# Soft mixture of experts in a four-layer gated decoder: dispatch and combine written out as one schedule of row tiles

## The chip, the cores and the metric

One core of a Trainium2 chip (trn2) runs the whole program in one launch. Times are microseconds of device time; the time of the kernel is the median of its runs. The engines are named as in the profile: PE is TensorE's matmuls, PEld its weight loads, DVE is VectorE, ACT is ScalarE, POOL is GpSimd, SP is SyncE, which here only issues DMAs.

## The reference

Four layers, each a gated cross-attention and a gated feed-forward block, over x of shape (8, 512, 256) in float32. The change touches one block, the feed-forward of the second layer, a soft mixture of 64 experts with 32 slots each:

```python
# _L1_ffn_ref(x, phi_w, phi_b, expert_w, expert_b); x is the layer-normalised row
logits = (einsum('tzd,ed->tze', x, phi_w) + phi_b).reshape(t, z, n, p)   # n = 64 experts, p = 32 slots
D = softmax(logits, axis=3)              # over the slots of an expert
C = softmax(logits, axis=2)              # over the experts of a slot
X_tilde = einsum('tznp,tzd->npd', D, x)  # dispatch: summed over all 8 * 512 rows
X_tilde = tanh(layernorm(clip(X_tilde, -33000.0, 65000.0)))
Y_tilde = einsum('npd,ndH->npH', X_tilde, expert_w) + expert_b[:, None, :]
Y = einsum('tznp,npH->tzH', C, Y_tilde)  # combine
# outside: x = x + tanh(g_ffn[1]) * Y
```

## The kernel before

The program keeps the whole activation X in SBUF (8 batches of 4 row tiles of 128 rows by 256) and runs ten stages one after the other, each in its own block, with all engines meeting between them (`Shared.release`). The stage of interest is `soft_moe_stage` (L1834); it has three blocks.

**Dispatch** (names `l1a_`, L1877 to L2103). The 2048 logits of a row tile are four groups of 512. The accumulator of X_tilde for half of the slots fills four PSUM banks, so the rows are gone through twice, once for each half; a tile of this stage is 128 rows by 512 logits, 8 to a batch and half, 128 in all. PE turns the normalised rows of a batch into columns (L2050), DVE splits them into a high part XH and a low part XL (L1872, L1873), and PE makes the logits of a tile from three products for each half of the depth, plus a bias product (`split_products` L1379, L1868). DVE takes the maximum of each expert's slots (L1951) and subtracts it (L1953), ACT takes the exponential (L2013), DVE sums and inverts (L1961, L1962), POOL multiplies (L2031), and PE accumulates (L2095). PE's logits run LEAD = 3 tiles ahead of its accumulation. All engines loop over pairs of batches. The layer norm of the next batch (L57 to L99: four moments, four aggregations, a chain of 19 steps on 128 x 4 elements, four normalisations) is cut into six pieces that DVE puts between two tiles (L1996), once in each half. Between the halves the pipeline runs empty: DVE waits for the accumulator and copies it to XS (L2005), then normalises batch 0 afresh, and only then PE starts again (L2070).

Ahead of the first tile DVE splits the bias row into three bf16 rows (L1931 to L1933, each over one row of 2048), and phi into high and low parts (ACT L2017, DVE L1937).

**Experts** (names `l1b_`). Four turns of 16 experts; in each turn SP loads expert weights in four DMAs of 1 MB (L2126) and 16 small bias rows (L2134, L2144). In the first turn the weight loads are issued ahead of the bias loads. DVE adds the bias (L2163).

**Combine** (names `l1c_`, L2193 to L2384). For each of the 32 row tiles: four logit groups in four banks, the maximum over the experts of a slot (L2244, L2246), the subtraction (L2249), exponentials of two halves (L2310), a sum over 2048 (L2257) and its inverse (L2258), one product on POOL (L2294), 16 transposes (L2359) with copies by ACT (L2315), 16 products with XS (L2367), and the addition to X (L2282). The statistics are computed a third time, in pieces between the tiles (L2275). PE makes the logits of tile t and then the output of tile t-1; after the last tile all engines go through one more set of logits and weights, for the zero rows behind X.

A wait in a chain of DVE steps is written out: `link` counts a step and waits for it at once, `settle` waits for all steps so far.

## Time and profile before

| | us |
|---|---|
| median of 3 runs | 6021.31 (6020.09 to 6023.7) |
| the profiled execution, its own time | 6013.37 |
| its span | 6011.6 |
| PE busy | 5234.0 (87%) |
| DVE busy | 4019.5 (67%) |
| ACT busy | 2018.3 (34%) |
| POOL busy | 1362.7 (23%) |
| dispatch, from its first instruction to the first of the next block | 2088.6 to 2742.8 |
| experts | 2742.8 to 2820.3 |
| combine | 2820.3 to 3455.0 |

Times such as 2088.6 are positions in the span. The three blocks follow each other and nothing of another stage overlaps them, so a microsecond less in one of them is one less in the whole. A window's line of the profile gives for each engine how much of the window it was busy and how many instructions it ran, and the TensorE clock that was granted, as a share of 2.4 GHz. A matmul's end is modelled, so its pace is better read from the starts of neighbouring groups than from their durations.

### The profile page before, as it was taken

To read this page: it belongs to the slowest core of one execution; us is meant where nothing else is said; L and a number is where in the kernel's file an instruction comes from. 1 tells how busy PE (TensorE), PEld (TensorE's weight loads), DVE (VectorE), ACT (ScalarE), POOL (GpSimd) and SP (SyncE) were. 2 spreads that over 40 slices of the span, in tenths; PEclk is the share of its full clock that TensorE was granted. 3 is DMA by queue.
4 is the path that set the end of the run, shared out by engine and by line. 5 is a ranking of instruction groups with operands and counts; after the bars stand their busy time and mean duration, and the time that the engine had idled before them with its cause. 6 is when DMAs were issued, how large, how long until landed. Compare 5 with 4: busy or idle time off the path is not lost. (4 is left out here: it accounts for less than half of the span.)

```text
span 6011.6 us, 76283 instructions
## 1 busy us (share of the span) xinstructions
PE 5234.0 (87%) x26566; PEld 3079.6 (51%) x26696; DVE 4019.5 (67%) x8857; ACT 2018.3 (34%) x2528; POOL 1362.7 (23%) x765
## 2 busy tenths in 40 slices
PE   5999999987999878785888869999699989997887
PEld 2444444433444456563766633333488863433776
DVE  6666666545777677776777765555577676666777
ACT  1333333332433311110222225445444426665222
POOL 2555555520444312220222211111000011110000
PEclk9999999998999989897999979999899989998998
DMA  1000000000000000004000000000100000000000
GB/s 57 8 4 4 4 4 1 1 5 22 8 8 8 15 1 1 1 1 126 0 0 0 0 32 8 4 8 1 48 0 0 0 16 11 8 4 27 0 0 28
DMA packets 74480, 70.97 MB, mean 12 GB/s; under 512 B 12146, under 2 KB 69555, under 8 KB 73971
## 3 DMA queue, kind: packets, MB, share of 16 engines
q1 hardware_dynamic: 74228, 67.78, 3.6%
q8 instruction: 138, 2.26, 0.2%
q14 instruction: 114, 0.93, 0.1%
HBM read 63.57 MB, written 4.19 MB: 11 GB/s over the span
## 5 line engine op out<-in xcount | busy, mean ns | idle before, releaser
L397 POOL TENSOR_TENSOR l0x_SU<-l0x_SU,l0x_PT 128x1024 f32<-128x1024 f32 x192 | 458.6, 2389 | 186.5 <-ACT l0x_PT L531 170.2
L641 DVE TENSOR_REDUCE l0x_mpart<-l0x_d 128x1 f32<-128x512 f32 x512 | 328.7, 684 | 250.4 <-PE l0x_d L445 240.0
L1116 DVE CUSTOM_DVE_ANT_0 l2x_masked_scores<-l2x_d,l2x_mbn 128x512 bf16<-128x512 f32 x512 | 329.0, 688 | 145.3 <-PE l2x_d L934 143.6
L531 ACT ACTIVATE l0x_PT<-l0x_a 128x1024 f32<-128x1024 f32 x256 | 262.1, 1024 | 481.7 <-PE l0x_a L466 481.7
L1018 ACT ACTIVATE l2x_PT<-l2x_a 128x1024 f32<-128x1024 f32 x256 | 262.4, 1025 | 349.0 <-PE l2x_a L950 348.5
L1119 DVE TENSOR_REDUCE l3x_negm<-l3x_d 128x1 bf16<-128x512 f32 x512 | 325.3, 686 | 73.4 <-PE l3x_d L934 67.3
L1018 ACT ACTIVATE l3x_PT<-l3x_a 128x1024 f32<-128x1024 f32 x256 | 261.6, 1025 | 207.5 <-PE l3x_a L950 206.2
L2367 PE MATMUL l1c_d<-l1f_XS,l1c_CT 128*128 128x256 f32 x1024 | 257.3, 402 | 58.5 <-DVEq L1874 39.4
L477 PE MATMUL l0x_o<-l0x_PT,l0x_V 128*64 128x512 f32 x1024 | 286.1, 639 | 0.0
L2294 POOL TENSOR_TENSOR l1c_CW<-l1c_LC,l1c_r 128x2048 f32<-128x2048 f32 x33 | 152.0, 4607 | 560.5 <-DVE l1c_r L2258 560.5
L2095 PE MATMUL l1a_acc<-l1a_XN,l1a_DW 128*128 128x256 f32 x1024 | 251.4, 390 | 22.9 <-POOL l1a_DW L2031 19.4
L2013 ACT ACTIVATE l1a_LC<-l1a_LC 128x512 f32<-128x512 f32 x134 | 84.6, 632 | 553.9 <-DVEq L1956 553.9
L2031 POOL TENSOR_TENSOR l1a_DW<-l1a_LC,l1a_r 128x512 f32<-128x512 f32 x134 | 140.9, 1052 | 532.7 <-DVE l1a_r L1962 528.1
L2367 PEld LDWEIGHTS l1c_d<-l1f_XS,l1c_CT 128*128 128x128 f32 x1024 | 197.9, 201 | 93.3 <-issue 41.6
L638 DVE TENSOR_REDUCE l1x_negm<-l1x_d 128x1 bf16<-128x512 f32 x256 | 164.3, 686 | 104.9 <-PE l1x_d L445 95.1
L2095 PEld LDWEIGHTS l1a_acc<-l1a_XN,l1a_DW 128*128 128x128 f32 x1024 | 199.4, 196 | 50.2 <-POOL l1a_DW L2031 25.7
L1379 PE MATMUL l2f_d<-l2f_w2h,l2f_HH 128*128 128x256 f32 x768 | 217.1, 283 | 6.5 <-DVEq L1474 5.3
L1379 PE MATMUL l2f_d<-l2f_w2h,l2f_HL 128*128 128x256 f32 x768 | 215.6, 281 | 0.0
L1379 PE MATMUL l2f_d<-l2f_w2l,l2f_HH 128*128 128x256 f32 x768 | 215.5, 281 | 0.0
L2315 ACT COPY l1c_CT<-l1c_a 128x512 f32<-128x512 f32 x128 | 71.9, 586 | 405.9 <-PE l1c_a L2359 404.2
L531 ACT ACTIVATE l1x_PT<-l1x_a 128x1024 f32<-128x1024 f32 x128 | 131.1, 1024 | 196.4 <-PE l1x_a L466 196.2
L1545 ACT ACTIVATE l2f_HF<-l2f_a,l2f_b 128x512 f32<-128x512 f32 x192 | 132.3, 689 | 188.1 <-PE l2f_a L1379 183.9
(540 smaller groups left out, 13409.5 us busy)
## 6 DMA issues: line engine op xcount, KB each, us to landing
l1b_EW<-in_L_expert_w SPq DMA_DIRECT2D x16, 1024.0 KB, 8.4
X<-in_x SPq DMA_DIRECT2D x1, 4096.0 KB, 14.1
l0x_CN<-in_ctx SPq DMA_DIRECT2D x8, 512.0 KB, 3.8
l1x_CN<-in_ctx SPq DMA_DIRECT2D x8, 512.0 KB, 3.9
l2x_CN<-in_ctx SPq DMA_DIRECT2D x8, 512.0 KB
l3x_CN<-in_ctx SPq DMA_DIRECT2D x8, 512.0 KB
out<-X SPq DMA_DIRECT2D x1, 4096.0 KB, 13.5
l2f_HF<-in_L_W SPq DMA_DIRECT2D x6, 512.0 KB, 4.9
```

Of the source, the lines that this page charges most:

```text
L397: nc.gpsimd.tensor_tensor(total, so_far, PT[:, u % NPT, :, :], ALU.add).then_inc(s_su, 1)
L477: last = mm(bank_o[HALF * e:HALF * (e + 1), :], V[:, b % VB, kc, h * HALF:(h + 1) * HALF], PT[:, u % NPT, e, :], start=kc == 0, stop=kc == ...
L531: nc.scalar.activation(PT[:, u % NPT, :, :], bank[:, :, :], ACT.Exp).then_inc(A.emptied, 1)
L638: nc.vector.tensor_reduce(negm[:, p % 2, qc, HALF * e:HALF * e + 1], bank, AX.X, ALU.max, negate=True).then_inc(Dv.emptied, 1)
L641: nc.vector.tensor_reduce(mpart[:, p % 2, qc, e, kh:kh + 1], bank, AX.X, ALU.max).then_inc(Dv.emptied, 1)
L1018: nc.scalar.activation(PT[:, n % NPT, :, :], bank[:, :, :], ACT.Exp).then_inc(A.emptied, 1)
L1116: nc.vector.tensor_tensor_reduce(masked_scores[:, Dv.at[step] % 3, :], bank, mbn[:, qc, :], -1.0, 3e38, ALU.add, ALU.min, least).then_inc( ...
L1119: nc.vector.tensor_reduce(least, bank, AX.X, ALU.max, negate=True).then_inc(Dv.emptied, 1)
L1379: last = pe.matmul(out, a, b, start=k == 0, stop=stop and k == len(products) - 1, skip_group_check=stop)
L2095: last = pe.matmul(acc[:, i // 2, (i % 2) * D:(i % 2) * D + D], DW[:, (u * TILES + k) % RING, j * P:(j + 1) * P], XN2[:, u, t, :], start=F ...
L2294: nc.gpsimd.tensor_tensor(CW[:, :].rearrange("p (n q) -> p n q", q=NP), LC[:, t % 2, :].rearrange("p (n q) -> p n q", q=NP), r[:, :].unsqu ...
L2367: last = pe.matmul(out[:, 0:D], CT[:, t % 2, s, :], XS[:, s, :], start=s == 0, stop=s == SC - 1)
```

## The change

Dispatch and combine are written out without loops, in one order of steps p that each engine goes through; banks are handed on by the class `Ring`, and `Patient` leaves out a wait that an earlier one already covers. The two halves of dispatch follow each other as windows 0 to 15 of 8 tiles without a break.

- The statistics of all 32 row tiles are computed at the head of dispatch (batch 0 first, then the other seven together) and kept (`mv`, `y`); only the four normalisations a batch stay in the loops, and they are made for each window and again in combine.
- Within a step DVE takes the maximum of tile p, subtracts for tile p-1, sums tile p-2 and inverts for tile p-3, so that no instruction waits for the one just in front of it. LEAD goes from 3 to 6. The high part XH is made by ACT, and XH, XL have two buffers; the normalised rows of dispatch have three.
- The accumulator is copied by ACT, bank by bank.
- The bias rows are split by POOL; phi is loaded in two DMAs.
- The first four expert loads are issued in dispatch; the other twelve stay where they were.
- In combine the output of a tile comes two tiles behind its logits (BEHIND = 2), LC has three buffers and CW two; the extra tile at the end goes.

```diff
-        XN = keep("XN", [P, T, D])
-        XH, XL = keep("XH", [P, DC, S], F32R), keep("XL", [P, DC, S], F32R)
-        st = statistics(nc, g, outer, "l1f_")
+        XH, XL = keep("XH", [P, 2, DC, S], F32R), keep("XL", [P, 2, DC, S], F32R)
+        mv, y = keep("mv", [P, B * T, 2]), keep("y", [P, B * T])
+        EW = keep("EW", [P, T, EC * DC, HO])
...
+            RING, LEAD = 4, 6
+            PER = T * 2
+            N = 2 * B * PER
+            fills = []
+            for n in range(-4, N):
+                if (n + 4) % PER == 0 and n + 4 < N:
+                    fills += [("xT", (n + 4) // PER, c) for c in range(DC)]
+                if n >= 0:
+                    fills.append(("lg", n))
+            Dv = Ring(g, [ctx.enter_context(nc.psum_tensor(f"l1a_d{i}", [P, 512], F32)) for i in range(4)], "l1a_d", fills)
...
+            def turn_at(p):
+                w = (p + 4) // PER
+                return w if (p + 4) % PER == 0 and w < 2 * B else None
 
             @block.sync
             def _(sp):
+                for c in range(DC):
+                    sp.dma_start(phi[:, c, :], dr["L1_phiT"].rearrange("(c p) n -> c p n", p=P)[c]).then_inc(s_w[c], 16)
+                sp.wait_ge(s_brow, 1)
+                for row in (0, 32, 64):
+                    sp.dma_start(brow[row:row + 1, :], dr["L1_phi_b"].rearrange("(o n) -> o n", o=1)).then_inc(s_brow, 16)
+                for t in range(T):
+                    sp.dma_start(EW[:, t, :, :], ew_rows[:, t * EC * DC:(t + 1) * EC * DC, :]).then_inc(s_ew[t], 16)
 
             @block.vector
             def _(dve):
...
+                statistics_of(0, 1)
+                normalised(0)
+                statistics_of(1, B)
                 for c in range(DC):
                     dve.wait_ge(s_phi, c + 1)
+                    ch.link(nc.vector.tensor_tensor(phi_l[:, c, :], phi[:, c, :], phi_h[:, c, :].bitcast(F32),
+                                                    ALU.subtract))
+                dve.eng.sem_inc(s_phl, 1)
+                for p in range(-4, N + 3):
+                    if (p + 7) % PER == 0 and 0 < (p + 7) // PER < 2 * B:
+                        normalised((p + 7) // PER)
+                    if 0 <= p < N:
+                        Dv.wait_filled(dve, ("lg", p))
+                        ch.step(nc.vector.tensor_reduce(m[:, p % RING, :], in_slots(Dv.bank(("lg", p))[:, :]), AX.X, ALU.max))
+                        after["max", p] = ch.n
+                    n = p - 1
+                    if 0 <= n < N:
+                        dve.wait_ge(s_v, after["max", n])
+                        if n >= RING:
+                            dve.wait_ge(s_dw, n - RING + 1)
+                        nc.vector.tensor_tensor(in_slots(LC[:, n % RING, :]), in_slots(Dv.bank(("lg", n))[:, :]),
+                                                m[:, n % RING, :].unsqueeze(2).to_broadcast([P, ngroup, NP]),
+                                                ALU.subtract).then_inc(Dv.emptied, 1)
+                    w = turn_at(p)
+                    if w is not None:
+                        for c in range(DC):
+                            dve.wait_ge(s_xh, w * DC + c + 1)
+                            nc.vector.tensor_tensor(XL[:, w % 2, c, :], Dv.bank(("xT", w, c))[:, :],
+                                                    XH[:, w % 2, c, :].bitcast(F32), ALU.subtract).then_inc(Dv.emptied, 1)
...
 
             @block.gpsimd
             def _(pool):
+                nc.gpsimd.memset(brow[:, :], 0.0).then_inc(s_brow, 1)
+                nc.gpsimd.memset(biasb[:, :], 0.0).then_inc(s_pch, 1)
+                pool.wait_ge(s_pch, 1)
+                pool.wait_ge(s_brow, 1 + 16 * 3)
+                links = 1
+                for parts in (((0, 65),), ((32, 64), (64, 65)), ((64, 65),)):
+                    for p0, p1 in parts:
+                        nc.gpsimd.tensor_copy(biasb[p0:p1, :], brow[p0:p1, :]).then_inc(s_pch, 1)
+                    links += len(parts)
+                    pool.wait_ge(s_pch, links)
+                    if parts[0][0] < 64:
+                        for p0, p1 in parts:
+                            nc.gpsimd.tensor_tensor(brow[p0:p1, :], brow[p0:p1, :], biasb[p0:p1, :],
+                                                    ALU.subtract).then_inc(s_pch, 1)
...
 
             @block.tensor
             def _(pe):
+                for p in range(-4, N + LEAD):
+                    w = turn_at(p)
+                    if w is not None:
+                        pe.wait_ge(s_xn, w + 1)
+                        for c in range(DC):
+                            step = ("xT", w, c)
+                            Dv.wait_room(pe, step)
+                            for t in range(T):
+                                last = nc.tensor.transpose(Dv.bank(step)[:, t * P:(t + 1) * P],
+                                                           XN3[:, w % 3, t, c * P:(c + 1) * P], g.ident[:, :])
+                            last.then_inc(Dv.filled, 1)
+                    if 0 <= p < N:
+                        step = ("lg", p)
+                        w, k = p // PER, p % PER
+                        pe.wait_ge(s_phl, 1)
+                        pe.wait_ge(s_bias, 1)
+                        Dv.wait_emptied(pe, ("xT", w, DC - 1))
+                        Dv.wait_room(pe, step)
+                        logits_of(nc.tensor, Dv.bank(step)[:, :], XH[:, w % 2, :, :], XL[:, w % 2, :, :], k // 2,
+                                  w // B * 2 + k % 2).then_inc(Dv.filled, 1)
+                    n = p - LEAD
+                    if n >= 0:
...
-                for t in range(T):
-                    load(ew_rows[:, t * EC * DC:(t + 1) * EC * DC, :], t)
...
+                for p in range(-1, N + BEHIND):
+                    b = turn_at(p)
+                    if b is not None:
+                        for c in range(DC):
+                            dve.wait_ge(s_xh, b * DC + c + 1)
+                            nc.vector.tensor_tensor(XL[:, b % 2, c, :], Dv.bank(("xT", b, c))[:, :],
+                                                    XH[:, b % 2, c, :].bitcast(F32), ALU.subtract).then_inc(Dv.emptied, 1)
+                    n = p - 1
+                    if 0 <= n < N:
+                        dve.wait_ge(s_exp, 2 * n + 2)
+                        if n >= 2:
+                            dve.wait_ge(s_cw, n - 1)
+                        ch.link(nc.vector.tensor_reduce(r[:, n % 2, :], by_slot(LC[:, n % 3, :]), AX.X, ALU.add))
+                        nc.vector.reciprocal(r[:, n % 2, :], r[:, n % 2, :]).then_inc(s_rec, 1)
+                    if 0 <= p < N:
...
+                    if p >= 0 and p % T == 0 and p // T + 1 < B:
+                        normalised(p // T + 1)
+                    n = p - BEHIND
+                    if n >= 0:
+                        Dv.wait_filled(dve, ("out", n))
+                        row = g.X[:, n * D:(n + 1) * D]
+                        nc.vector.scalar_tensor_tensor(row, Dv.bank(("out", n))[:, 0:D], g.tg[:, 5:6], row,
+                                                       ALU.mult, ALU.add).then_inc(Dv.emptied, 1)
```

In combine each step of TensorE is: the turn of a batch where one is due (p = 4b - 1), the four logit groups of tile p, each behind the subtraction of the same group of tile p-1, and the transposes and products of tile p-2. ScalarE's step is: the high parts of a turn, then the copies of transposes 0 and 1 of tile p-2, the first exponential of tile p, copies 2 and 3, the second exponential.

## Rows read from the trace of the kernel before

**Rows 1.** Windows of dispatch and combine: window, its length, busy time (instructions) of PE, PEld, DVE, ACT, POOL; clock, DMA.
```profile
2128.00:2742.80 614.80, 499.98 (x2070) 390.19 (x2104) 484.92 (x1140) 84.62 (x134) 140.85 (x134) 0.92 0.00 1
2826.00:3455.00 629.00, 540.34 (x2507) 425.59 (x2532) 457.32 (x684) 136.88 (x194) 152.03 (x33) 0.94 0.00 0
```
**Rows 2.** Waits, dispatch's row first, then combine's: us in total, times, longest.
```profile
PE l1a_d L2050 <- DVEq L1999: 73.1, 16, 5.1
...
PE l1c_d L2367 <- DVEq L1874: 39.4, 8, 5.2
...
PE l1c_d L2340 <- DVEq L2278: 14.9, 8, 2.1
```
**Rows 3.** A window of the attention stage in front, columns as in rows 1.
```profile
1800.00:2080.00 280.00, 276.53 (x1324) 129.26 (x1323) 204.48 (x276) 103.46 (x127) 122.06 (x51) 1.00 0.01 4
```
**Rows 4.** Timeline of PE in dispatch: start us, duration us, what.
```profile
2418.97 0.58 PE L1379 MATMUL l1a_d<-l1f_phi_h,l1f_XH 128*128 128x512 f32 x1
...
2420.77 1.89 PE L2095 MATMUL l1a_acc<-l1a_XN,l1a_DW 128*128 128x256 f32 x8
2422.31 0.58 PE L1379 MATMUL l1a_d<-l1f_phi_h,l1f_XH 128*128 128x512 f32 x1
```
**Rows 5.** Groups of instructions in dispatch, 2200 to 2400: busy us, mean ns | idle before.
```profile
L1953 DVE TENSOR_TENSOR l1a_LC<-l1a_d,l1a_m 128x512 f32<-128x512 f32 x45 | 31.1, 692 | 5.0
```
**Rows 6.** Timeline of PE in combine: logits, transposes, next tile's transposes; a turn.
```profile
2908.36 0.58 PE L1379 MATMUL l1c_lg<-l1f_phi_h,l1f_XH 128*128 128x512 f32 x1
...
2915.00 1.04 PE L2359 MATMUL l1c_a<-ident,l1c_CW 128*128 128x128 f32 x8
...
2930.63 1.04 PE L2359 MATMUL l1c_a<-ident,l1c_CW 128*128 128x128 f32 x8
...
3115.57 1.35 PE L2340 MATMUL l1c_d<-ident,l1f_XN 128*128 128x128 f32 x8 [1.82 <-DVEq L2278]
```
**Rows 7.** Timeline of PE between the halves of dispatch.
```profile
2437.65 1.86 PE L2070 MATMUL l1a_acc<-l1f_zeros 128*128 128x512 bf16 x4 [11.65 <-DVEq L1969]
```
**Rows 8.** Timeline of dispatch's head.
```profile
2096.84 1.21 DVE L1931 CAST l1a_part<-l1a_brow 1x2048 bf16<-1x2048 f32 x1 [6.44 <-DMA l1a_phi<-in_L_phiT]
...
2109.68 4.62 DVE L1937 TENSOR_TENSOR l1f_phi_l<-l1a_phi,l1f_phi_h 128x2048 fp32r<-128x2048 f32 x2
2114.90 1.41 DVE L86 BATCH_NORM_STATS2 l1f_six<-X 128x6 f32<-128x256 f32 x4 [0.61 <-DVE l1f_phi_l L1937]
...
2120.66 1.51 DVE L99 TENSOR_SCALAR l1a_XN<-X,l1f_mv,l1f_y 128x256 f32<-128x256 f32 x4
...
2128.21 0.80 PE L1379 MATMUL l1a_d<-l1f_phi_h,l1f_XH 128*128 128x512 f32 x1 [2.27 <-DVEq L1874]
```
**Rows 9.** Groups of POOL instructions over the whole span, columns as in rows 5.
```profile
L2294 POOL TENSOR_TENSOR l1c_CW<-l1c_LC,l1c_r 128x2048 f32<-128x2048 f32 x33 | 152.0, 4607 | 560.5 <-DVE l1c_r L2258 560.5
...
L382 POOL CAST l0x_KHI<-l0x_F 128x512 fp32r<-128x512 f32 x32 | 19.6, 611 | 2.1
```
**Rows 10.** Timeline of combine: two POOL products, and DVE beside each.
```profile
2850.29 4.53 POOL L2294 TENSOR_TENSOR l1c_CW<-l1c_LC,l1c_r 128x2048 f32<-128x2048 f32 x1 [108.70 <-DVE l1c_r L2258]
...
2852.93 2.48 DVE L2249 TENSOR_TENSOR l1c_LC<-l1c_lg,l1c_m 128x512 f32<-128x512 f32 x4
...
3108.81 4.62 POOL L2294 TENSOR_TENSOR l1c_CW<-l1c_LC,l1c_r 128x2048 f32<-128x2048 f32 x1 [14.29 <-DVE l1c_r L2258]
...
3108.99 4.46 DVE L63 TENSOR_TENSOR l1f_t<-l1f_t,l1f_mv 128x4 f32<-128x4 f32 x1
```
**Rows 11.** Timeline of the experts' first turn.
```profile
2762.30 1.42 DVE L2163 TENSOR_TENSOR l1f_XS<-l1b_d,l1b_EB 128x256 f32 x4 [6.71 <-DMA l1b_EB<-in_L_expert_b]
```
**Rows 12.** Timeline of combine's head and end.
```profile
2826.11 1.51 DVE L99 TENSOR_SCALAR l1f_XN<-X,l1f_mv,l1f_y 128x256 f32<-128x256 f32 x4
...
3445.41 3.72 DVE L2257 TENSOR_REDUCE l1c_r<-l1c_LC 128x32 f32<-128x2048 f32 x1 [1.67 <-ACT l1c_LC L2310]
...
3449.59 4.50 POOL L2294 TENSOR_TENSOR l1c_CW<-l1c_LC,l1c_r 128x2048 f32<-128x2048 f32 x1 [11.28 <-DVE l1c_r L2258]
```

527 lines of the change are left out of this document (211 added, 316 removed).

## The prediction

> **What bounds the kernel now.** Read first how busy the engines are in the two stages that are rewritten. Dispatch (2128.0 to 2742.8 us of the span) and combine (2826 to 3455) take 614.8 and 629 us; TensorE is busy for 500.0 and 540.3 of them, VectorE for 484.9 and 457.3, and the granted clock is 0.92 and 0.94 [rows 1]. No engine is full, and no single one sets the pace: the two hand work to each other. Second, the waits of TensorE: the row turn of each batch (L2050) waits for VectorE 16 times, 73.1 us in all, which is 4.6 us a batch. In combine the turn (L2340) waits 14.9 us and the products behind it (L2367) 39.4 us, 8 times each, together 6.8 us a batch [rows 2]. Third, a window of the attention stage before this one, which is written out without loops: there TensorE is busy for 276.53 of 280 us at a clock of 1.00 [rows 3]. So the idle time lies at the batch seams, where VectorE computes statistics between two tiles, and behind such waits part of the work runs at 1.2 instead of 2.4 GHz.
>
> **Dispatch, per tile.** At the full clock the logits of a tile start at 2418.97, its accumulation at 2420.77 and the next logits at 2422.31: 1.80 + 1.54 = 3.34 us [rows 4]. VectorE has, per tile, a maximum, a subtraction and a sum, all over 512 columns at 0.69 us [rows 5], and a short reciprocal; 2.4 us with the issue gaps. Per window of 8 tiles the changed kernel adds four normalisations and two subtractions of the low part, 1.6 + 1.4 us; the high part goes to ScalarE, the statistics go altogether. That is 22 us against TensorE's 8 x 3.34 = 26.7 plus a turn. TensorE becomes the bound, and the pipeline of 6 tiles (LEAD) gives every hand-over more than one tile of slack, with one exception: at a turn two of the four banks hold columns, so the second logits behind it wait for a subtraction that comes behind the maximum of the first, about 1.9 us, of which the 1.54 us accumulation hides all but 0.35. The turn itself is 8 transposes, 1.35 us as measured in combine [rows 6]. So a turn costs 1.7 us.
>
> From the first logits: filling the pipeline to the first accumulation 16.1 us (four logits of 1.6, the first colder, then four VectorE slots of 2.4, slot 4 with its two subtractions, and one normalisation); 122 tiles x 3.34 = 407.5; 14 turns x 1.7 = 23.8; the last 6 accumulations 9.2; the last copy of four banks, now on ScalarE, 2.8; zeroing 0.5. Sum 459.9. The seam between the halves, where TensorE now waits 11.65 us before it begins again [rows 7], is gone; the copies of the first half lie beside the next tile's logits (1.80 us cover two copies of 512 columns, if ScalarE takes about the 0.69 that VectorE takes for as many).
>
> **Dispatch, its head.** Now the first logits come at 2128.21. The bias rows take VectorE 13 us in front of phi_l; that work moves to GpSimd, and the statistics of all 32 tiles move in its place. VectorE: batch 0 with its normalisation takes, as now, 7.3 us (2114.90 to 2122.17), so until about 2097; the moments of the other 28 tiles are 28 x 0.35 = 9.9; their aggregation and the chain of 19 short steps take 4.35 for four tiles, for 28 some 6.7 (0.1 for each more, an estimate), until 2113.6; then phi_l 4.62 and two low parts 1.5 [rows 8]. Undisturbed, that ends at 2119.7. GpSimd starts when the bias has landed, behind phi, which comes at 2096.84 now, so about 2098. By its rows a 2048-wide operation with two inputs takes 4.6 us and a cast of 512 columns 0.61, so 2.4 for 2048 [rows 9]: four casts and three subtractions are 24 us, ready at about 2122.3. But the two engines get in each other's way: the step L63 of VectorE, a product of 4 elements in a chain whose 19 steps together take under 4.35 us [rows 8], took 4.46 us by itself and ended with the GpSimd operation that began at 3108.81, while subtractions out of PSUM during another such operation (2850.29) took their usual 0.62 each [rows 10]. The chain of 19 steps falls into GpSimd's last three operations, each of which lets a step or two through. I take it to be finished at 2125.4, phi_l at 2130.0, the first logits at 2131.6: 3.4 us later than now. Bounds: 2122.5 (no collision) and 2140, if a cast to bf16 costs as much as a subtraction.
>
> The Trainium skill (SBUF — State Buffer, section on who interferes with whom) says that a VectorE instruction with two SBUF inputs, or in a two-port mode, excludes a GpSimd instruction that reads SBUF for its whole length. By that rule the head comes out at 2131.6, without it at 2122.5; the trace agrees with its 4.46 us, and with the PSUM-fed subtractions that were not held up. It speaks against moving long work to GpSimd beside a statistics chain.
>
> Dispatch ends at 2131.6 + 459.9 = 2591.5 instead of 2742.7: 151.2 us less.
>
> **Experts.** The first four weight loads no longer stand ahead of the bias loads, for which the first addition now waits 6.71 us [rows 11]. Behind that wait the products themselves end about 2 us before; so I take 2.0, between 0 and 6.7. The other 12 loads and three turns stay. In dispatch the four loads run on an idle queue.
>
> **Combine.** A tile takes TensorE 6.64 us of logits (2908.36 to 2915.00) and 8.99 of transposes and products, with the next tile's transposes at 2930.63: 15.63 us [rows 6]. VectorE's 457.3 us over 33 tiles are 13.9 each, with the statistics and the high parts in them [rows 1]; without, a sum of 3.72 [rows 12], four maxima of 0.69, four subtractions of 0.62 and short steps make some 10 us, and per batch 1.6 + 1.4. In the new order it waits for the output of tile p-2 at the end of its slot, and the sum of p-1 and the maxima of p stand behind that wait; but the logits of the next slot need only subtractions that stand in front of it, so there are 5 us of slack. GpSimd's 4.6 us end 9 us into the slot and are needed 13 us later. Turns: 1.35 us, and 0.4 for the bank that the last output holds. Head: the statistics of batch 0, 5.76 us by the same steps in dispatch (2114.90 to 2120.66 [rows 8]), fall away in front of the normalisation at 2826.11 [rows 12]. The subtraction of tile 1, now at 2852.93 [rows 10], comes at 2853.4 - 5.76 because of a normalisation ahead of it, and the logits of tile 2 start 0.8 later, at 2848.5. From there 30 x 15.63 = 468.9, 7 turns x 1.75 = 12.3, two slots without logits 18.0, last addition 1.0: 3348.7. The 33rd GpSimd product, which now ends at 3454.1, behind all else [rows 12], is not made; so the stage ends 105.4 us earlier.
>
> **Sum.** 151.2 + 2.0 + 105.4 = 258.6 us. The profiled execution took 6013.37 us (span 6011.6), the median of the three runs is 6021.31, 0.13% above; I take the saving off the median: 5762.7, rounded **5763 us**. The other stages are untouched.
>
> **Rivals.** *A, the forecast:* TensorE-bound seams, 5763; its own range 5745 (no collision in the head, no stall at turns) to 5790 (late bias, 1 us more at every turn). For it: VectorE has 20% slack in dispatch and a third in combine. Chance 0.70.
> *B, the seams stay:* the waits at turns come from bank order and not from the statistics. All of rows 2 kept is 15 x 4.6 + 7 x 6.8 = 117 us less saved, 5880; half of it, which I take because the statistics surely stood in part of those waits, 5821. Against it: the turned batch is now normalised three tiles ahead. Chance 0.25.
> *C, slower:* combine becomes a serial chain. If the next logits did have to wait for VectorE's work behind the output wait, each slot would be 15.63 plus that output's addition, the sum of 3.72, four maxima and a subtraction with their gaps, some 9 us: 30 slots x 9 = 270 more, 6033. It decides as soon as a slot exceeds 24 us (258.6 / 30 over the forecast). Against it stands the order of the code. Chance 0.02.
> *D, the text:* the written-out streams reach TensorE slower than it works. Per tile dispatch has 30 records in 3.34 us, 111 ns each; the attention stage runs 2647 in 280 us, 106 ns each, without a gap [rows 3]. It would have to be 135 ns for no gain. Chance 0.02, around 6020 (same or slower, half each). The last 0.01 is for a gain of another origin.
>
> **How the numbers follow.** A difference within 0.2% (12 us) is about what a measurement of this kernel can't tell from none. Faster 0.96, same 0.01, slower 0.03. The range reaches from A's lower end, widened to 5740, over most of B: to 5840; what lies outside is about 0.2.
>
> **What would show it.** Right: dispatch near 463 us from its first logits with TensorE busy over 95% and the clock at 1.00; combine near 525; the wait before the row turns under 1 us; first logits near 2131 with a short VectorE step of several us beside GpSimd. B: turns waiting 2 to 4 us for VectorE. C: transposes of combine waiting for GpSimd each tile. D: TensorE idle with no releaser. Wrong as a whole, if either stage is still above 570 us.

## The result and the profile after

The changed kernel takes 5738.28 us, median of 4 runs (5734.86 to 5744.87), against 6020.70 for the kernel before on the same chip (4 runs): a ratio of 0.9533, 95% interval 0.9517 to 0.955, 282.4 us less. Forecast were 5763 and a range of 5740 to 5840. The direction came out as forecast, and so did the mechanism in the main; the time lies 1.7 us below the low end, so the bounds of some terms were too narrow. The profiled execution spans 5733.1 us, 278.5 less than the 6011.6 of before.

By stage, in us; "head" is from the first instruction of dispatch to its first logits, and "rest" all other stages together:

| | head | dispatch | experts | combine | rest |
|---|---|---|---|---|---|
| before | 39.4 | 614.8 | 77.4 | 634.7 | 4645.4 |
| forecast | 42.8 | 459.9 | 75.4 | 529.3 | 4645.4 |
| after | 38.3 | 450.5 | 75.4 | 527.0 | 4641.9 |

The misses are 4.5 us of head, 9.4 of dispatch, 2.3 of combine and 3.5 outside the change: 19.7, and with the table's rounding they are the difference between the forecast 258.6 and 278.5. The time itself was missed by 24.4 us (5762.7 against 5738.3). The other 4.5 are no term of the program: the forecast took the saving off a median that lay 9.7 us above the span of its profile (6021.3, 6011.6), and the changed kernel's median lies 5.2 above its own.

First the windows of the head, dispatch and combine of the changed kernel, columns as in [rows 1]:

```profile
2090.00:2128.40 38.40, 1.98 (x9) 1.61 (x9) 36.23 (x112) 4.91 (x4) 23.29 (x9) 0.52 0.49 165
...
2128.40:2578.90 450.50, 445.82 (x2050) 355.86 (x2050) 307.31 (x602) 101.00 (x166) 134.64 (x128) 1.00 0.00 1
...
2654.30:3181.30 527.00, 505.76 (x2496) 402.71 (x2496) 335.67 (x432) 145.17 (x208) 146.02 (x33) 0.99 0.00 1
```

TensorE is busy for 99% of dispatch and 96% of combine, at clocks of 1.00 and 0.99. In [rows 1] it was 81% and 86% at 0.92 and 0.94. For nearly the same instructions it was busy 500.0 us before and 445.8 now: 54 of the 164 us that dispatch lost in length were not idle time. Most of them were matmuls at the lower of the two clock levels, 1.2 GHz instead of 2.4 (an estimate from the mean clock: 0.08 of 500 us are 40). VectorE's instructions fall from 1140 to 602.

The waits of dispatch, then of combine (engine, tile and line, whom it waited for, us in total, times, longest):

```profile
DVE l1a_m L1964 <- PE l1a_d L1870: 128.6, 96, 3.5
...
PE l1a_d L1379 <- DVE l1a_LC L1971: 2.1, 2, 1.4
```
```profile
DVE X L2261 <- PE l1c_d L2346: 171.7, 32, 8.9
...
PE l1c_d L2346 <- ACT l1c_CT L2292: 9.8, 32, 0.3
```

The direction has turned round. The 73.1 us that TensorE's turns waited for VectorE [rows 2] are gone, and VectorE waits 96 times for a tile's logits. In combine it waits for every output, as forecast, and TensorE feels that only at the turns (below).

A turn in dispatch and the tile behind it, TensorE's timeline (start, duration, what):

```profile
2302.52 1.04 PE L2055 MATMUL l1a_d<-ident,l1a_XN 128*128 128x128 f32 x8
2303.31 0.48 PE L1379 MATMUL l1a_d<-l1f_phi_h,l1f_XH 128*128 128x512 f32 x1
...
2305.00 1.89 PE L2080 MATMUL l1a_acc<-l1a_XN,l1a_DW 128*128 128x256 f32 x8
2306.54 0.58 PE L1379 MATMUL l1a_d<-l1f_phi_h,l1f_XH 128*128 128x512 f32 x1
```

The eight transposes hold the next logits back by 2303.31 - 2302.52 = 0.79 us, not 1.35, and the logits behind the turn start 1.54 us after the accumulation, the same as in [rows 4]: the 0.35 us stall does not exist. From accumulation to accumulation a slot with a turn takes 4.22 us where the others take 3.34, so the turn costs 0.88. In combine:

```profile
2864.64 1.04 PE L2338 MATMUL l1c_a<-ident,l1c_CW 128*128 128x128 f32 x8
...
2880.32 1.04 PE L2338 MATMUL l1c_a<-ident,l1c_CW 128*128 128x128 f32 x8
...
2889.55 1.40 PE L2319 MATMUL l1c_d<-ident,l1c_XN 128*128 128x128 f32 x8
...
2897.25 1.04 PE L2338 MATMUL l1c_a<-ident,l1c_CW 128*128 128x128 f32 x8
```

A tile is 15.68 us (15.63 forecast), one with a turn 16.93, so the turn costs 1.25 and not 1.75. Start by start, its fifth transpose comes 0.41 us after the fourth, the others 0.11: the 0.3 us for the bank that the last output holds are there, as forecast, and it is the transposes that were priced too high, as in dispatch.

The head, GpSimd first and then VectorE:

```profile
2098.66 1.89 POOL L2026 CAST l1f_biasb<-l1a_brow 65x2048 bf16<-65x2048 f32 x1 [5.03 <-DMA l1a_brow<-in_L_phi_b]
2100.62 4.06 POOL L2031 TENSOR_TENSOR l1a_brow<-l1a_brow,l1f_biasb 65x2048 f32<-65x2048 f32 x1
2104.75 3.83 POOL L2026 CAST l1f_biasb<-l1a_brow 32x2048 bf16<-32x2048 f32 x2
2108.66 8.21 POOL L2031 TENSOR_TENSOR l1a_brow<-l1a_brow,l1f_biasb 32x2048 f32<-32x2048 f32 x2
2116.94 1.88 POOL L2026 CAST l1f_biasb<-l1a_brow 1x2048 bf16<-1x2048 f32 x1
```
```profile
2098.81 9.24 DVE L1933 BATCH_NORM_STATS2 l1a_six<-X 128x6 f32<-128x256 f32 x28
2108.08 1.95 DVE L1936 BATCH_NORM_AGGREGATE l1f_mv<-l1a_six 128x2 f32<-128x6 f32 x28
2110.07 2.67 DVE L57 TENSOR_SCALAR l1f_mv<-l1f_mv 128x28 f32<-128x28 f32 x1
2112.78 0.18 DVE L58 TENSOR_SCALAR l1a_t<-l1f_mv 128x28 int32<-128x28 int32 x1
2112.99 3.92 DVE L59 TENSOR_SCALAR l1f_y<-l1a_t 128x28 int32<-128x28 int32 x1
2116.95 1.92 DVE L62 TENSOR_TENSOR l1a_t<-l1f_y 128x28 f32<-128x28 f32 x1
```

Three short steps of VectorE are long, and each ends with a GpSimd instruction: L57 at 2112.74 with the first of the two subtractions (2108.66 + 8.21/2 = 2112.77), L59 at 2116.91 with the second (2116.87), L62 at 2118.87 with the last cast (2118.82). That is the collision that the prediction took from [rows 10], 8.0 us in all. The first logits come 38.3 us after the stage begins (42.8 forecast).

### The profile page after: what moved, and what is told of

Same layout as the page of the kernel before. It is cut to its first block and busy times, and to the rows that moved or that the text cites. A ratio compares the mean times of both kernels' runs of the same rounds, so it can differ in the third digit from the quotient of the medians.

```text
span 5733.1 us, 72191 instructions
## 1 busy us (share of the span) xinstructions
PE 5147.4 (90%) x26602; PEld 3018.1 (53%) x26602; DVE 3723.8 (65%) x8105; ACT 2043.3 (36%) x2576; POOL 1373.7 (24%) x767
## 5 line engine op out<-in xcount | busy, mean ns | idle before, releaser
L2346 PE MATMUL l1c_d<-l1f_XS,l1c_CT 128*128 128x256 f32 x1024 | 239.5, 382 | 9.8 <-ACT l1c_CT L2292 9.8
L934 PE MATMUL l3x_d<-l3x_KQA 32*128 32x512 f32 x512 | 158.3, 502 | 29.6 <-DVE l3x_negm L1119 14.2
```

Of the source, the lines that this page charges most:

```text
L934: mm(out[:, 0, :], KQA[rows, s, 1, qc * P:(qc + 1) * P], KQA[rows, s, 0, :], start=True, stop=True).then_inc(Dv.filled, 1)
L2346: last = nc.tensor.matmul(Dv.bank(("out", n))[:, 0:D], CT[:, n % 2, s, :], XS[:, s, :], start=s == 0, stop=s == SC - 1)
```

## The experiments

Two theories of the 282 us stood against each other. **S:** the statistics between the tiles were what was paid, and with them gone any order would do. **D:** the depth is what pays (logits 6 tiles ahead, output 2 behind): VectorE's lumps no longer reach TensorE, whatever they are. The columns of the table, in us, are from the profiled executions: head and dispatch together, combine, and the two later feed-forward stages, whose code no kernel changes (layer 2 to the start of layer 3, and layer 3 from its first product to the end).

| kernel | time | head + dispatch | combine | layer 2 | layer 3 |
|---|---|---|---|---|---|
| before | 6020 | 654.2 | 634.7 | 628.5 | 459.3 |
| changed | 5738.3 | 488.8 | 527.0 | 627.5 | 455.5 |
| after_again | 5737.2 | 488.8 | 527.0 | 627.9 | 455.2 |
| stats_again | 5785.3 | 517.8 | 539.4 | 628.1 | 461.9 |
| shallow | 5937.9 | 526.0 | 688.5 | 627.9 | 455.2 |
| before_stats_once | 5880.8 | 561.2 | 591.8 | 628.9 | 455.9 |
| bias_on_dve | 5752.7 | 494.8 | 527.1 | 628.0 | 465.9 |
| phi_first | 5731.8 | 483.3 | 526.4 | 628.6 | 455.4 |
| head_best | 5745.9 | 497.7 | 526.4 | 628.6 | 455.4 |
| chained | 5770.3 | 487.4 | 528.2 | 656.6 | 455.5 |
| chained_pad | 5746.5 | 487.2 | 528.2 | 629.7 | 462.2 |
| rows_back | 5734.2 | 482.7 | 526.7 | 628.6 | 455.5 |
| best1 | 5733.4 | 483.8 | 526.4 | 628.5 | 455.4 |
| best2 | 5733.4 | 478.3 | 526.4 | 628.6 | 462.2 |

Between profiles the stages ahead of dispatch move besides by up to 6 us in all, the experts and the attention stages by up to 2.5. A kernel whose time stands without a range was run once, and single runs of one kernel lie up to 10 us apart (the changed kernel's above), so differences of a few us are read from the stages and not from the times. Combine of stats_again is counted with the statistics of batch 0 in front of it.

**after_again**, the changed kernel unchanged, for a second measurement beside the others.

> The changed kernel once more, as the reference of this group of runs. Dispatch (from its first logits to the next block) 450 us, experts 75.4, combine 527.0, its head 38 us; in all 0.953 of the kernel before. If the stages differ by over 2 us from the first profile, differences of that size say nothing in the other runs.

Measured: 5737.2 us (5734.55 to 5737.99), ratio 0.953 (0.9514 to 0.9546), and head, dispatch, experts and combine within 0.1 us of the first profile, the two later stages within 0.4. The lengths of these stages can be read to half a microsecond, which the medians can't.

**stats_again** computes the statistics for every window and every batch of combine, in VectorE's new order:

```diff
-                statistics_of(1, B)
...
                     if (p + 7) % PER == 0 and 0 < (p + 7) // PER < 2 * B:
+                        statistics_of((p + 7) // PER % B, (p + 7) // PER % B + 1)
                         normalised((p + 7) // PER)
...
                 def normalised(b):
+                    statistics_of(b, b + 1)
```

> The changed kernel with the statistics computed anew in front of every normalisation, in dispatch and in combine, and not at the head. Theory S (the statistics at the seams were what kept TensorE waiting): TensorE waits about as long at every turn as in the kernel before, 4.6 us, so dispatch grows by 15 x 4.6 = 69 us to about 520, and combine by some 7 x 6.8 = 48. Theory D (the depth of the pipeline and the order on VectorE carry it): VectorE was idle for 1.3 us of nearly every tile, about 8 us a window, and the statistics take 5.8 and up to 2 more where they collide with GpSimd; the average just fits, but VectorE falls back by 7 us at one place where it may fall back by about 4, so dispatch grows by 1 to 3 us a window, 16 to 48 us, and combine by under 2 us a batch. The head gets shorter by the statistics of 28 tiles, and is then bounded by the bias, about 10 us earlier.

Measured: 5785.3 us, 48 more, of which 6.7 are in layer 3. Dispatch behind its first logits is 485.2, 34.7 more: 8.1 while the pipeline fills, where batch 1's statistics now stand behind the first maximum, and 26.5 from the first to the last accumulation, 1.9 at each of 14 turns. The head is 5.7 shorter, combine 12.4 longer. Waits of TensorE in its dispatch:

```profile
PE l1a_d L1379 <- DVE l1a_LC L1971: 19.3, 16, 1.4
PE l1a_d L2055 <- DVE l1a_LC L1971: 6.6, 11, 4.4
```

VectorE's work of 5.8 us a window shows in TensorE with 1.9; the depth swallows the rest. S had dispatch at about 520 and combine 48 longer; D's 16 to 48 and under 2 a batch hold.

**shallow** puts the depth back (LEAD stays one above the old 3) and leaves the statistics at the head:

```diff
-            RING, LEAD = 4, 6
+            RING, LEAD = 4, 4
...
-            N, BEHIND = B * T, 2
+            N, BEHIND = B * T, 1
```

> The changed kernel with the accumulation 4 tiles behind the logits instead of 6, and in combine the output 1 tile behind instead of 2. Theory D: in dispatch the weights of tile p-4 come 2.4 us of VectorE and 1.3 of GpSimd after the logits of tile p-1, TensorE has 3.34 us of work until it wants them, so it waits about 0.4 us a tile and dispatch grows by about 50 us. In combine the product of GpSimd ends 9.5 us into the slot and TensorE wants it at 6.5: 3 us a tile, 95 to 100 us more. Theory S: the depth is not what counts, both stages within 10 us of the changed kernel.

Measured: 5937.9 us, 200 more; dispatch 37 more (50 expected by D), combine 161.5 more (95 to 100 expected). Windows of its dispatch and combine, and the wait behind the second:

```profile
2131.50:2619.20 487.70, 460.78 (x2050) 355.86 (x2050) 307.60 (x602) 100.81 (x166) 134.41 (x128) 0.99 0.00 1
2695.60:3384.10 688.50, 569.90 (x2496) 445.52 (x2496) 335.71 (x432) 144.12 (x208) 144.97 (x32) 0.90 0.00 1
```
```profile
PE l1c_a L2338 <- POOL l1c_CW L2271: 106.0, 32, 9.0
```

TensorE waits for GpSimd at each of the 32 tiles, 3.3 us on average: one tile behind, the weights of tile p-1 are wanted as soon as the logits of tile p are done, and sum, inverse and the 4.6 us product don't fit into 6.6 us of logits. The idle time grows by 97 us (118.6 instead of 21.2), which is what the expectation had; the other 64 are the same 2496 matmuls at a clock of 0.90 instead of 0.99. Here a wait of 106 us at every tile was paid for one and a half times over. This is rival C at a smaller size, and in combine the depth of 2 is what avoids it. It also settles the second half of S: with the statistics gone, any order will not do.

**before_stats_once** is the kernel before with its loops, its depth and its order of instructions, but the statistics computed once at the head and only the normalisations in the loops:

```diff
-                                for piece in pieces[2 * k:2 * k + 2]:
-                                    piece()
+                                if k == 2:
+                                    apply_now(ch, lambda t: g.X[:, bass.ds(pair * (2 * ROW) + ((u + 1) * ROW + t * D), D)],
+                                              lambda t: XN2[:, 1 - u, t, :], pair * (2 * T) + (u + 1) * T, range(T))
```

> The kernel before with its loops, depths and orders as they were, only the statistics computed once at the head of dispatch; the four normalisations of a batch stand at one place in the loop. Theory S: most of the gain is here already: the waits of TensorE before the turns of dispatch (73 us) and most of those in combine (54 us) go, together with the restart between the halves about 120 us less, 0.98 of the kernel before. Theory D: every hand-over between VectorE and TensorE stays as short as it was, and the waits go only in part: 40 to 90 us less, 0.985 to 0.993. If neither, under 40 us less, the statistics hardly count in either order.

Measured: 5880.8 us (5877.2 to 5882.8), ratio 0.9771 (0.9754 to 0.9787): 139 us less than the kernel before, more than either theory gave it, although its head is 16.7 us longer. Windows of its dispatch and combine, and one wait in the second:

```profile
2145.00:2650.00 505.00, 467.40 (x2104) 363.01 (x2104) 392.86 (x680) 84.74 (x134) 140.38 (x134) 0.99 0.00 0
2730.00:3321.00 591.00, 531.34 (x2532) 422.90 (x2530) 398.26 (x463) 138.57 (x194) 152.69 (x33) 0.95 0.00 0
```
```profile
PE l1c_d L2382 <- DVEq L1881: 41.1, 8, 5.2
```

With the statistics gone the clock in dispatch is 0.99 and not 0.92 [rows 1], with loops and LEAD = 3 as they were, and the 73.1 us of waits before the row turns are gone; 24.9 us remain behind the turns, where the logits wait for the columns. In combine the 14.9 us at the turn are gone too, but the other wait of [rows 2], 39.4 us, is still there with 41.1: it stands behind VectorE's high and low parts of the columns, not behind the statistics. The two halves of the change overlap:

| saved, us | statistics at each seam | statistics once |
|---|---|---|
| old order and depth | 0 | 139 |
| new order and depth | 235 | 282 |

The statistics cost 139 us in the old order and 48 in the new; by head, dispatch and combine alone it is 136 and 41. Neither theory holds alone: either part by itself takes most of the waits of dispatch away, and the order with its depth is the larger part. The order without the depth is not: shallow and before_stats_once both have the statistics at the head, and shallow's combine is 688.5 us against 591.8. What goes only with the new order is the 41.1 us wait of combine, the empty pipeline between the halves and the extra tile; no run prices the last two apart.

**chained** puts VectorE's order within a slot back to what it was: maximum, a wait for it, the subtraction of the same tile, then sum, a wait, inverse; in combine VectorE makes the high part again.

```diff
-                        ch.step(nc.vector.tensor_reduce(m[:, p % RING, :], in_slots(Dv.bank(("lg", p))[:, :]), AX.X, ALU.max))
-                        after["max", p] = ch.n
-                    n = p - 1
+                        ch.link(nc.vector.tensor_reduce(m[:, p % RING, :], in_slots(Dv.bank(("lg", p))[:, :]), AX.X, ALU.max))
```

> The changed kernel with VectorE's order inside a slot put back to that of the kernel before: maximum of tile p, a wait for it, the subtraction of the same tile, then sum, a wait, and inverse of tile p-1; in combine the high part of the columns is made by VectorE again. The depth (6 tiles of logits ahead, output 2 behind) and the statistics at the head stay. Theory P (TensorE is the bound and depth absorbs the rest): VectorE has some 22 us of work in a window of 27 us; three more waits of 0.1 to 0.2 us a tile bring it to 24 or 25, and dispatch stays within 450 to 460, combine within 526 to 532; in all 5737 to 5755. Rival O (the staggered order of VectorE is what made it fast): VectorE becomes the bound with over 27 us a window, dispatch 470 to 500, in all 5760 to 5790.

Measured: 5770.3 us, which by itself would speak for O. The stages say otherwise: head and dispatch 487.4 (1.4 less than the changed kernel), combine 528.2. From the first to the last accumulation dispatch takes 430.1 us in both kernels. P holds: the staggered order, which looks like the heart of the new code, is worth nothing here. The time was lost 1900 us after the start of dispatch, in the feed-forward of layer 2, which took 29 us more. VectorE's timeline there, at the second round of its loop:

```profile
4121.27 0.38 DVE L1330 TENSOR_TENSOR l2f_L<-l2f_d,l2f_bg 128x6 f32<-128x6 f32 x4 [3.24 <-issue]
4123.69 0.38 DVE L1334 MAX8 l2f_M<-l2f_L 128x8 f32<-128x8 f32 x4 [2.04 <-issue]
```

"Issue" is idle time without a releaser. It comes in each of the 7 later rounds, 37 us in all, and the DMA view of that stage shows what goes with it (queue, packets, MB, share):

```profile
q14 instruction: 37, 0.30, 0.2%
```

In the changed kernel the same queue has 3 packets in that stage. Hence the next kernel.

**chained_pad** is chained with 64 fills of a 128x1 column in VectorE's stream of combine, where it has slack:

```diff
+                    if 8 <= p < 12:
+                        for i in range(16):
+                            ch.step(nc.vector.memset(pad[:, 16 * (p - 8) + i:16 * (p - 8) + i + 1], 0.0))
```

> The kernel with the old order of VectorE in its slots, and 64 short fills of a buffer of its own (128x1 each) in VectorE's stream of combine, 16 in each of four slots that have 5 us of slack. The kernel without them lost 28 us in the feed-forward of the next layer, whose code nobody touched: VectorE waits there 7 times for issue, 5.3 us each, and its instruction queue brings 37 packets instead of 3. Theory K (the place of the code: the loop of that stage no longer stays loaded): with 64 instructions more in front of it the loop lies elsewhere and the stage is back at 560 us with 3 packets; dispatch and combine as without the pad (446 and 528), in all near 5742 to 5746. Rival Q (the order of VectorE has to do with it): it stays at 588 us, 5770.

Measured: 5746.5 us. The stage is back at 629.7 us without any wait for issue, and its queue has:

```profile
q14 instruction: 3, 0.02, 0.0%
```

More instructions, 24 us faster, and layer 3 is 6.7 us longer besides (462.2). That speaks for theory K against Q; no view shows where the code lies, so the place itself is inferred. What an edit does to the place of later code can be larger than what it does where it stands.

**bias_on_dve** splits the bias row on VectorE again; GpSimd is idle at the head.

```diff
+                for row in (0, 32, 64):
+                    ch.link(nc.vector.tensor_copy(part[:, :], brow[:, :]))
+                    ch.link(nc.vector.tensor_copy(biasb[row:row + 1, :], part[:, :]))
+                    ch.link(nc.vector.tensor_tensor(brow[:, :], brow[:, :], part[:, :], ALU.subtract))
```

> The changed kernel with the bias row split on VectorE again, over one partition at a time as in the kernel before, behind the normalisation of batch 0; GpSimd does nothing at the head of dispatch. The changed kernel has 38.2 us from the start of dispatch to its first logits. Theory L (GpSimd's operations hold up VectorE's short steps): the three steps L57, L59 and L62 that took 2.67, 3.92 and 1.92 us go back to about 0.2 us each, 8 us less; the bias split costs VectorE 13 us as before, so phi_l ends about 5 us later and the head is 41 to 45 us. Rival M (those steps are long for a reason of VectorE's own, their shape or their place): they stay at 2 to 4 us with GpSimd idle, and the head is 49 to 53 us. Dispatch behind the first logits 450, combine 527 in both. In all 5741 to 5745 by L, 5749 to 5753 by M.

Measured: 5752.7 us. VectorE's timeline at the steps in question, and TensorE's first logits:

```profile
2123.62 0.18 DVE L57 TENSOR_SCALAR l1f_mv<-l1f_mv 128x28 f32<-128x28 f32 x1
2123.84 0.18 DVE L58 TENSOR_SCALAR l1a_t<-l1f_mv 128x28 int32<-128x28 int32 x1
2124.05 0.18 DVE L59 TENSOR_SCALAR l1f_y<-l1a_t 128x28 int32<-128x28 int32 x1
2124.27 0.19 DVE L62 TENSOR_TENSOR l1a_t<-l1f_y 128x28 f32<-128x28 f32 x1
...
2133.99 0.77 PE L1379 MATMUL l1a_d<-l1f_phi_h,l1f_XH 128*128 128x512 f32 x1 [33.84 <-DVE l1f_XL L1983]
```

Same shapes, same place, 0.18 us each: theory L. The first logits come 43.5 us after the stage begins, within L's 41 to 45 and not M's 49 to 53 (VectorE works 13.9 us on the bias, fill included), and head and dispatch are 6.0 longer than with GpSimd's help: worth its collision, by 6 us. The time as a whole fell into M's range only because layer 3 took 10.4 us more (465.9 instead of 455.5), at a granted clock of 0.92 instead of 0.95.

**phi_first** moves the statistics of batches 1 to 7 behind phi_l and the first low parts:

```diff
-                statistics_of(1, B)
...
+                    if p == -4:
+                        statistics_of(1, B)
```

> The changed kernel with the statistics of batches 1 to 7 moved behind phi_l and the first two low parts of the columns (in slot -4 of VectorE). They then lie beside the first logits. phi is there at about 8 us after the block starts and phi_l would be made at 16 to 23 us; the bias rows are ready at 28.7 us in the changed kernel, or later where phi_l (two SBUF inputs) excludes GpSimd while it runs. If the bias ends last: the head is 30 to 34 us instead of 38.2, TensorE's first logits wait for GpSimd. The statistics (some 20 us with the short steps) then stand between the first logits and VectorE's first maximum, so four logits fill the banks and TensorE waits for them: what the head gives is taken back in dispatch, which goes from 450.5 to 452 to 460. Theory T (VectorE's work ahead of its first maximum sets the end): sum of head and dispatch is that of the changed kernel, 488.8, within 3 us, in all 5735 to 5741. Rival U (TensorE's start sets it): 4 to 8 us less, 5730 to 5734.

Measured: 5731.8 us; head 32.6, dispatch 450.7, together 5.5 less. By the number that is U (4 to 8 less), and T (within 3) missed. But TensorE's earlier start is not the only thing that moved: VectorE's first maximum came 36.5 us after the stage begins instead of 41.7, because the collision with the short steps had all but gone (one of 1.33 us is left). In its place phi_l collides, 9.81 us instead of 4.62, and GpSimd's instructions beside it grow too (a subtraction of 5.98 us instead of 4.06). So this run alone doesn't tell T's mechanism from U's; best1 does.

**head_best** also loads the bias between the halves of phi, so GpSimd starts about 2.5 us earlier:

```diff
+                sp.dma_start(phi[:, 1, :], dr["L1_phiT"].rearrange("(c p) n -> c p n", p=P)[1]).then_inc(s_w[1], 16)
                 for t in range(T):
```

> As the kernel with phi_l first, and the bias rows are loaded between the two halves of phi, so that GpSimd starts about 2 us earlier. By theory T (VectorE's work ahead of its first maximum sets the end) 0 to 2 us less than the changed kernel, ratio to the kernel before 0.9525 to 0.953; by rival U (TensorE's start sets it) 6 to 10 us less, ratio 0.951 to 0.952. Dispatch and combine themselves as in the changed kernel but for what the statistics take at the start.

Measured: 5745.9 us (5744.4 to 5746.9), ratio 0.9544 (0.9531 to 0.9557): 9 us slower than the changed kernel, and 14 slower than phi_first, from which only the order of loads sets it apart (head and dispatch 497.7 against 483.3). Both theories missed. GpSimd, earlier by 2.5 us, now meets batch 0's steps; VectorE's timeline:

```profile
2098.86 3.91 DVE L62 TENSOR_TENSOR l1a_t<-l1f_y 128x4 f32<-128x4 f32 x1
...
2104.98 12.07 DVE L1946 TENSOR_SCALAR l1a_XN<-X,l1f_mv,l1f_y 128x256 f32<-128x256 f32 x4
```

Four normalisations that take 1.4 us take 12.07 and end with GpSimd's last instruction, and all statistics stand behind them. The first logits come at 32.5 us, no later than in phi_first, but the first maximum at 47.7 instead of 36.5 and the first accumulation at 64.5 instead of 50.0.

**rows_back** is the changed kernel with the bias rows in the opposite order, so that five GpSimd instructions do instead of eight:

```diff
-                for parts in (((0, 65),), ((32, 64), (64, 65)), ((64, 65),)):
+                for p0, p1 in ((0, 65), (0, 64), (0, 1)):
```

> The changed kernel with the three bias rows in the opposite order, the first split in row 64, the second in row 32, the third in row 0, so that each of GpSimd's steps is one instruction: five instead of eight, 2 x 4.1 + 3 x 1.9 = 13.9 us instead of 22 to 24. VectorE's order is the changed kernel's. Theory L (a VectorE step out of SBUF waits for GpSimd's running instruction): GpSimd ends near 2112.7 and only the first of the 19 short steps, issued near 2110.1, can wait for it (2.7 us in the changed kernel); the two others (3.9 and 1.9 us) take 0.2. First logits 5 to 6 us earlier, the head 32 to 33.5 us instead of 38.3, all else the same: 5731 to 5733. Rival M' (the steps are held up by something else than the instruction running beside them): the head stays at 37 to 39 us.

Measured: 5734.2 us; head 32.6 (32 to 33.5 expected, 37 to 39 by M'), with dispatch 6.1 less. GpSimd's last instruction and the VectorE step that it still holds up, which end together (the step before it, L57, takes 0.69 us):

```profile
2113.41 1.88 POOL L2026 CAST l1f_biasb<-l1a_brow 1x2048 bf16<-1x2048 f32 x1
```
```profile
2113.42 1.91 DVE L58 TENSOR_SCALAR l1a_t<-l1f_mv 128x28 int32<-128x28 int32 x1
```

Once more L: the cost of the collision followed the length of GpSimd's work, with VectorE's instructions unchanged.

**best1** is phi_first with this order of rows.

> The kernel with phi_l first and the bias rows in the opposite order. There the first logits wait for GpSimd, whose eight instructions took 24.0 us with phi_l between them; five take 13.9 and phi_l, which excludes them, 4.6 more at most. First logits near 2119 instead of 2124.7 (head 28 to 30 us), and VectorE's statistics behind them, 19 us without a wait for GpSimd, end near 2122 to 2124 instead of 2126.8. Since VectorE's first maximum sets the end of the fill, head and dispatch together come to 479 to 481 us (changed kernel 488.8, phi_l first 483.3). In all 5727 to 5730, ratio 0.9515 to 0.9525, if the code of the later stages comes to lie as well as in the changed kernel; if its place costs a loop of a later stage its instruction loads, 11 to 30 us more, in the stages behind, at an unchanged dispatch and combine.

Measured: 5733.4 us, 5 runs (5731.2 to 5739.2), ratio 0.9524 (0.9511 to 0.9537). Head and dispatch 483.8, no better than either part alone (482.7 and 483.3), and above the 479 to 481 expected. The logits come at 26.6 us, 6.0 earlier than in either, and yet VectorE's first maximum comes at 35.4 (35.9 and 36.5) and the first accumulation at 50.5 (49.4 and 50.0): the earlier logits only fill the four banks and wait. This is T's mechanism, VectorE's work ahead of its first maximum sets the end. (The 2124.7 that the expectation gives for phi_first is a later matmul; its first logits start at 2123.0.)

**best2** takes work out of that stretch: batch 1 alone at the head, batches 2 to 7 a few instructions a slot in windows 0 to 5.

```diff
+                    if p == -4:
+                        statistics_of(1, 2)
+                    if p >= 1 and p // PER + 2 < B:
+                        spread(p // PER + 2, p % PER)
```

> As the kernel with phi_l first and the bias rows in the opposite order, but only batch 1 has its statistics at the head; those of batches 2 to 7 lie in windows 0 to 5, spread over seven slots each (two, one and one moments, four aggregations, three parts of the chain). Theory (slack covers it): VectorE has 22 us of work in a window in which TensorE has 27.6, the statistics add 5.8; VectorE just becomes the bound, at under 1 us a window, 0 to 5 us in all, while the fill is 10 us shorter (24 moments 7.9, aggregation 1.7, shorter chain 0.4). Head and dispatch together 472 to 477 us, in all 5720 to 5726. Rival (every lump of VectorE's work shows in TensorE as in the kernel with all statistics again, 2.2 us a window, 13 in all): no gain or 3 us slower than the kernel before it in this list.

Measured: 5733.4 us, 4 runs (5730.5 to 5739.3), ratio 0.9522 (0.9507 to 0.9536). Head and dispatch 478.3, 10.5 less than the changed kernel and 5.5 less than best1, 1.3 above the upper end expected; the whole misses its 5720 to 5726. The same window of best1 and of best2:

```profile
2150.00:2570.00 420.00, 417.91 (x1914) 337.20 (x1944) 291.13 (x570) 93.54 (x153) 129.20 (x123) 1.00 0.00 1
```
```profile
2150.00:2570.00 420.00, 417.91 (x1914) 337.44 (x1945) 310.12 (x700) 92.92 (x152) 128.73 (x123) 1.00 0.00 1
```

VectorE works 19 us more and TensorE's busy time is equal to 0.01 us: spread over slots the statistics are free, in one lump (stats_again) 1.9 us a window. The gain doesn't reach the total in the profiled execution, because layer 3 takes 462.2 us there and not 455.4, and the stages ahead of dispatch and the experts 4.5 us more than in best1. best1 and best2 can't be told from the changed kernel by their intervals; by their stages they are 5.0 and 10.5 us better.

## Why the prediction was right, and where it missed

- **What bounds the kernel:** right, but for one cause. The idle time lay at the seams, and part of the work ran at the lower clock behind it. The clock rose to 1.00 when the waits went. That VectorE's statistics were what stood there holds for dispatch and for the turns of combine; the largest wait of combine, 39.4 us, outlived them with 41.1 in before_stats_once.
- **Dispatch, tile by tile:** right. 1.80 + 1.54 us [rows 4] hold, and VectorE's 307.3 us in 16 windows are 19.2 each, below the 22 given.
- **Dispatch, the turn:** the step that failed. It read: "So a turn costs 1.7 us", from 1.35 us of transposes [rows 6] and a 0.35 us stall. It costs 0.88, and 14 x 0.82 = 11.5 us is more than the whole miss of dispatch; with the same term in combine it is 15 of the 24.4 us by which the time was missed. Two errors are in it. 1.35 is a duration with a modelled end, of a group that stood behind a wait of 1.82 us, where the text reads all other paces from starts: 0.79 us from the first transpose to the next logits. And the stall came from 1.9 us of VectorE's hand-over; its two instructions start 0.6 us apart and last 0.7, so some 1.3 us (an estimate), less than the 1.54 us accumulation covers. The fill was 17.2 us (16.1; its terms as listed, 6.4 + 9.6 + 1.4 + 1.6, add up to 19), first to last accumulation 430.1 (440.5), the end 3.2 (3.3).
- **Dispatch, its head:** the mechanism was right, its size was not. The prediction let the collision hold up the chain from 2113.6 to 2125.4, 11.8 us, and it cost 8.0, since GpSimd's casts took 1.9 us and its subtractions 4.1 where 2.4 and 4.6 had been taken (the 24 us that it adds up are 23.4 by its own prices, and were 20.2). Counted from the start of the stage, GpSimd was ready after 28.7 us and not 33.5, the chain finished after 32.1 and not 36.6, and the first logits came 1.1 us earlier than before, not 3.4 later. By the Trainium skill (SBUF — State Buffer, section on who interferes with whom) a VectorE instruction in a two-port mode, or with two SBUF inputs where the GpSimd instruction reads SBUF, and a GpSimd instruction exclude each other for the whole length of the one that came first, and single-input steps such as L57 and L59 (tensor_scalar) are among those that can take a two-port mode. The trace agrees with 2.67, 3.92 and 1.92 us for steps of 0.18, while the 28 moments kept their 0.33 us each.
- **Experts:** 2.0 us, as forecast, and in the first turn no addition waits for a bias load any more. That the number matches is in part luck: the same code took 75.4 to 77.9 us in the other profiles of the new order.
- **Combine:** right to 2.3 us. The 7 turns at 1.25 instead of 1.75 are 3.5 us, by the same 1.35 us for the transposes; the tile was 0.05 longer, 1.5 us in 30.
- **"The other stages are untouched":** their code was, their time not. Layer 3 took 3.8 and 4.1 us less in the two profiles of the changed kernel. Over all kernels it took 455 to 466, and length and clock go together: 455.5 us at 0.95, 459.3 and 462 at 0.94, 465.9 at 0.92, with VectorE's and ScalarE's busy time the same to 0.4 us. So it is TensorE at its lower level for a longer part of the stage; what sends it there no run here shows.
- **The rivals:** B fell (TensorE waits 2 us in dispatch where it had 73), though its premise, waits that don't come from the statistics, was true of 41 us of combine; the new order removed those as well. C fell (15.7 us a slot, 24 needed), though shallow shows that it was close: with the output one tile behind, combine is 688.5 us. D fell: the streams show no gap.
- **The range:** its low end, 5740, let the head and the stall move but kept 1.35 us for the transposes, and nothing for the rest of the program. Turns at the 0.88 and 1.25 that the starts give would have put it near 5725 (14 x 0.82 and 7 x 0.5 less).

## What to carry to other kernels

Before a repeated term enters a sum, read it start to start at the full clock; a duration behind a wait is an upper bound, and the range needs its lower one. An engine that must feed another can do its side work nearly free if the consumer has tiles in store (six in dispatch here, two in combine) and the work is cut to the slack of a slot; which of its instructions come first within the slot mattered little here. A wait that goes together with others may have another cause: remove one suspect alone and see which waits stay. Look at the unchanged stages too before a difference is put down to the edit: a timed total mixes both.

## What the runs showed of the hardware

- GpSimd took as long for 1 partition as for 65: 1.88 and 1.89 us for a cast of 2048 columns, and 4.1 us for a subtraction over 65 or 32. Fewer instructions are the gain, not fewer rows.
- Moving GpSimd's chain 2.5 us earlier cost 14 us (head_best against phi_first), since 1.4 us of normalisations became 12.07 us beside it.
- A fill on GpSimd holds up a short VectorE step too. In the changed kernel the step of batch 0 that takes 0.17 us with GpSimd idle (bias_on_dve) ends with the second of GpSimd's two fills, a microsecond in every kernel that has them:

```profile
2091.82 1.81 POOL L2020 MEMSET l1f_biasb<- 128x2048 bf16 x1
...
2092.51 1.15 DVE L57 TENSOR_SCALAR l1f_mv<-l1f_mv 128x4 f32<-128x4 f32 x1
```

- In chained VectorE stood idle 5.3 us in each of 7 rounds of an unchanged loop while 37 instruction packets came where 3 do, as if the loop were loaded anew each time. 64 more instructions ahead of it took it away.
- VectorE's records of 0.69 us overlap. Its timeline in the changed kernel:

```profile
2402.51 0.69 DVE L1964 TENSOR_REDUCE l1a_m<-l1a_d 128x16 f32<-128x512 f32 x1 [1.30 <-PE l1a_d L1870]
2403.12 0.68 DVE L1971 TENSOR_TENSOR l1a_LC<-l1a_d,l1a_m 128x512 f32<-128x512 f32 x1
2403.72 0.67 DVE L1983 TENSOR_REDUCE l1a_r<-l1a_LC 128x16 f32<-128x512 f32 x1
```

Three instructions of 512 columns start 0.6 us apart, 0.09 less than each lasts: where none waits for the one before it, a row of them is 13% shorter than the sum of its durations.
